# Eight layers on eight cores: keys and queries of the small-head attentions made up front, value matmuls moved back, square-root tables loaded at stage ends

## The chip, the cores and the metric

The program runs on all 8 cores of one Trainium2 chip, each core on its own batch row; no core waits for another. The metric is device microseconds (us) of the slowest core, the median of several executions. A core has five engines with queues of their own: TensorE (PE, matmuls into PSUM), VectorE (DVE), ScalarE (ACT), GpSimd (POOL) and SyncE (SP, which issues the loads here). They meet only at semaphores.

## The reference

Four attention layers against a shared context of 1601 rows alternate with four feed-forward layers, each behind a layer norm and a residual sum. The change is made in the first and the last attention, which have 16 heads of 8 columns, and, by a small edit, at the ends of the stages.

```python
x = x + _L0_xattn_ref(_layernorm(x), ctx_512, ctx_512, ...)   # 16 heads of 8
x = x + _L0_ffn_ref(_layernorm(x), ...)
x = x + _L1_xattn_ref(_layernorm(x), ctx_512, ...)
...
x = x + _L3_xattn_ref(_layernorm(x), ctx_512, ...)            # 16 heads of 8
x = x + _L3_ffn_ref(_layernorm(x), ...)

qh = (q @ Wq + bq).reshape(B, LQ, HEADS, D_K).transpose(0, 2, 1, 3)
kh = (k @ Wk + bk)...; vh = (v @ Wv + bv)...
attn = softmax(einsum('bhqd,bhkd->bhqk', qh, kh) * scale)
concat = einsum('bhqk,bhkd->bhqd', attn, vh)...
return concat @ Wo + bo
```

## The kernel before

Eight stages run one after the other: a0, f0, a1, f1, a2, f2, a3, f3. Each stage is one or more blocks; a block ends when all engines have arrived. `small_attention` is a0 and a3. Per core there are 256 queries (two halves of 128), 1601 context rows (13 tiles, 7 chunks of two tiles, the last chunk of one short tile) and 16 heads, taken in 4 groups of 4. A **unit** is one group with one half of the queries, so a stage has 8 units. Queries and keys are kept in fp16 as a high part, and a low part in other rows of the same tile, so that one matmul adds both.

For each unit the engines do the following.

- `M` (L455): 12 matmuls of 512 columns and one set of four with 65 columns give the scores a first time, for the maximum alone; DVE reduces each from PSUM (L673, L671). They run a unit ahead of the rest, through three PSUM banks.
- `MF` (L683) and `Q2` (L489): DVE forms the negated maximum, PE turns it into a row, and ACT copies it in four pieces (L588) into a row of the query tile.
- `S` (L421): scores per chunk into one of two PSUM slots; ACT takes the exponential (L559) into one of four buffers. The first `S` of a unit waits for the four copies of its `Q2`; each `S` waits until the exponential two chunks earlier has emptied its slot.
- `PV` (L441): 16 matmuls per chunk (8 in the short one) add the values into the single bank `ps_o`, and ACT takes the sum out at the end (`A`, L595).

Ahead of the units stands the **head**: layer norm, the context split, the keys of group 0 (`K`, PE L389 and L390; ACT copies the high part, L541; DVE adds the low part from PSUM, L644, the step `KD`), the queries of group 0 (`Q1`, L483; POOL lays them into the block-diagonal tile, L724, the step `QD`) and the values (`V`, L471). Keys and queries of groups 1 to 3 are made inside the units, through the same two slots that `S` uses. On the side, POOL and ACT split the expert weights of a later stage into two fp16 parts (`ExpertSplit`, the step `E`, 16 jobs through three staging buffers; 12 of the jobs round and subtract, of these ACT rounds every second one, L207, and POOL the others, L223).

The order on each engine comes from one list: every step has a time (in tiles, 13 to the unit), the list is sorted by it, and each engine works through its own steps in that order. The place of a step relative to the others is thus set by the numbers in the list alone.

A stage begins with `moments` or a layer norm: DVE's statistics, then a square root on ACT (L516, L1390, L1689, L1189, L156), which needs a table that the stage before had exchanged for another.

Of the kernel before, what the change touches and what calls it, by code (L numbers as in the profile page):

```python
# [12 lines left out]
F16 = mybir.dt.float16  # L13
# [103 lines left out]

def layer_norm(nc, g, name, ahead):
# [50 lines left out]
class ExpertSplit:  # L169

# [27 lines left out]
    def by_scalar(self, job):  # L198

        return job % 2 == 0 and len(self.jobs[job][3]) == 2  # L200
# [8 lines left out]
    def rest(self, pool, job):  # L209
# [9 lines left out]
        if self.by_scalar(job):  # L219

            pool.wait_ge(self.rounded, job // 2 + 1)
# [10 lines left out]
def small_attention(nc, g, name, w, ahead, scale, experts, first=None):  # L232
# [13 lines left out]
    with ExitStack() as c:  # L246
# [24 lines left out]
        kj, k_high, kc, vj, vf = sem("k_made"), sem("k_high"), sem("k_split"), sem("v_made"), sem("v_out")  # L271
# [19 lines left out]
        timed = []  # L291
        for h in range(2):
            timed += [(head - 1 + 0.1 * h, dict(kind="K", g=0, half=h)), (head - 0.5 + 2 * h, dict(kind="KD", g=0, half=h))]
        for k in range(len(SIXES)):
            timed.append((head + 1.2 + 2 * k, dict(kind="V", six=k)))
        for n in range(1, G):
            for h in range(2):
                when = -3.1 + 4 * h if n == 1 else 2 * KT * (n - 1) - 8 + 6 * h
                timed += [(when, dict(kind="K", g=n, half=h)), (when + 2.5, dict(kind="KD", g=n, half=h))]
        for u in range(G * QT):  # L300
# [5 lines left out]
            if f["q"] == 0:  # L306
                timed += [(window - 6, dict(kind="Q1", g=f["g"])), (window - 5.9, dict(kind="QD", g=f["g"]))]
# [17 lines left out]
        turns = [op for op in plan.steps if op["kind"] in ("S", "K", "V")]  # L325
# [49 lines left out]
        def _(pe):  # L375
# [34 lines left out]
            def emit(op):  # L410
# [96 lines left out]
        def _(act):  # L507
# [29 lines left out]
            def keys_out(op):  # L537
# [3 lines left out]
                nc.scalar.activation(k16[:, op["g"], c0:c0 + n], op["slot"][:, 0:n], ACT.Copy).then_inc(k_high, 1)  # L541
# [8 lines left out]
            def emit(op):  # L550
# [22 lines left out]
                elif k == "Q1":  # L573

                    act.wait_ge(mj, at(op, "mj"))
                    if op["g"]:

                        act.wait_ge(qb, op["g"])
                    nc.scalar.activation(qneg[:, :], op["bank"][:, 0:S], ACT.Identity, bias=bqn[:, op["g"]:op["g"] + 1],
                                         scale=g.cols[:, 9:10]).then_inc(qx, 1)  # L580
# [1891 lines left out]
```

## Time and profile before

| | us |
|---|---|
| median of 3 runs (633.02 to 634.0) | 633.47 |
| profiled execution, its own time | 634.94 |
| span of its slowest core, from first to last instruction | 633.1 |
| a0, start to the start of f0 | 137.3 |
| a3, start to the start of f3 | about 128.5 (466.0 to 594.5) |

In the profile, a time stands from the span's start; a matmul's duration includes its way through the array, so that matmuls overlap, and the step from one start to the next is what PE pays. "x2" behind a row is two instructions merged. What stands in square brackets is the idle time of the engine before the row, and what ended it. Line numbers are those of the kernel before.

### The profile page before, as it was taken

Reading aid. Unit: us, or ns where it says so; the run is one execution under the profiler, and the core shown is the slowest. Engines: PE = TensorE matmul, PEld = TensorE weight load, DVE = VectorE, ACT = ScalarE, POOL = GpSimd, SP = SyncE. Lnnn points to the kernel's source line nnn. Section 1 sums busy time; section 2 is a strip of 40 time slices with the busy share of each in tenths; the row PEclk is TensorE's granted clock in tenths of the full one; section 3 lists DMA queues with packets and bytes.
Section 4 is the critical chain, followed back from the end, with each engine's and each line's share of the span. In section 5 each row is a group of like instructions: output and inputs, shape, how many; then the busy total and the mean of one; then the engine's idle time right before and its main releaser. Section 6 shows DMA issues by size and latency. Waiting matters only on the chain. (4 is left out here: it accounts for less than half of the span.)

```text
span 633.1 us, 10362 instructions; the slowest of 8 cores (627.1 to 633.1 us)
## 1 busy us (share of the span) xinstructions
PE 481.1 (76%) x3866; PEld 241.2 (38%) x3866; DVE 356.0 (56%) x735; ACT 307.7 (49%) x520; POOL 277.2 (44%) x216
## 2 busy tenths in 40 slices
PE   1798989945744899999999733485945889899586
PEld 0333334422621345455445322133623334344254
DVE  4867667513935855655563046224645777684174
ACT  4367667741335244434444303333651777677553
POOL 3127558202700088777778900030541376591024
PEclk9979899985556999999999955565976899899799
DMA  7202110022001000000000000001010011110000
GB/s 170 77 2 58 28 51 23 6 59 47 0 0 34 1 2 1 1 1 1 1 1 2 1 11 0 1 1 57 2 54 0 3 55 39 52 39 22 1 1 9
DMA packets 10623, 14.42 MB, mean 23 GB/s; under 512 B 3451, under 2 KB 5506, under 8 KB 10446
## 3 DMA queue, kind: packets, MB, share of 16 engines
q1 hardware_dynamic: 10254, 12.94, 7.6%
q10 hardware_dynamic: 320, 0.82, 0.7%
q8 instruction: 31, 0.51, 0.3%
q14 instruction: 18, 0.15, 0.1%
HBM read 13.62 MB, written 0.13 MB: 22 GB/s over the span
## 5 line engine op out<-in xcount | busy, mean ns | idle before, releaser
L673 DVE TENSOR_REDUCE a_mx<-a_ps_m 128x1 f32<-128x512 f32 x192 | 127.0, 689 | 54.3 <-PE a_ps_m L455 53.4
L559 ACT ACTIVATE a_prob<-a_ps_s 128x1024 f32<-128x1024 f32 (+1 forms) x112 | 105.6, 961 | 47.5 <-PE a_ps_s L421 46.3
L1261 DVE TENSOR_REDUCE a_mx<-a_ps_m 128x1 f32<-128x400 f32 (+1 forms) x128 | 69.8, 571 | 41.4 <-PE a_ps_m L1146 40.1
L1209 ACT ACTIVATE a_prob<-a_ps_s 128x1024 f32<-128x1024 f32 (+1 forms) x56 | 53.5, 961 | 71.5 <-PE a_ps_s L1123 71.3
L455 PE MATMUL a_ps_m<-a_k,a_q 128*128 128x512 f16 (+1 forms) x256 | 78.7, 358 | 8.7 <-POOLq L727 5.4
L1311 POOL TENSOR_TENSOR a_sum_w<-a_sum_w,a_prob 128x1024 f32<-128x1024 f32 x32 | 75.2, 2350 | 12.5 <-ACT a_prob L1209 9.3
L421 PE MATMUL a_ps_s<-a_q,a_k 128*128 128x512 f16 (+1 forms) x208 | 66.3, 397 | 14.2 <-DVE a_k L644 13.9
L441 PE MATMUL a_ps_o<-a_prob,a_v 128*9 128x128 f32 (+1 forms) x1664 | 67.2, 279 | 0.7 <-ACT a_prob L559 0.7
L724 POOL TENSOR_TENSOR a_q<-a_qf,a_qneg 32x256 f16<-32x256 f32 x32 | 21.4, 669 | 77.9 <-ACT a_qf L581 61.4
L1135 PE MATMUL a_ps_o<-a_prob,ctx_v 128*64 128x256 f32 (+1 forms) x416 | 52.0, 387 | 0.0
L441 PEld LDWEIGHTS a_ps_o<-a_prob,a_v 128*9 128x9 f32 (+1 forms) x1664 | 35.1, 91 | 40.9 <-issue 32.5
L1307 POOL TENSOR_TENSOR a_sum_w<-a_prob 128x1024 f32<-128x1024 f32 x8 | 18.9, 2357 | 64.1 <-ACT a_prob L1209 64.1
L226 POOL TENSOR_SCALAR a_raw_w<-a_raw_w 128x512 f32<-128x512 f32 (+1 forms) x24 | 36.7, 1529 | 20.7 <-ACT f_w L207 19.1
L1146 PE MATMUL a_ps_m<-ctx_a,a_q_a 128*128 128x400 f16 (+1 forms) x128 | 41.3, 345 | 3.3 <-DVE a_mx L1261 1.6
L1123 PE MATMUL a_ps_s<-a_q_b,ctx_b 65*128 65x512 f16 (+1 forms) x104 | 39.5, 380 | 0.0
L1122 PE MATMUL a_ps_s<-a_q_a,ctx_a 128*128 128x512 f16 (+1 forms) x104 | 39.5, 379 | 0.0
L455 PEld LDWEIGHTS a_ps_m<-a_k,a_q 128*128 128x128 f16 x256 | 21.9, 100 | 44.6 <-issue 19.9
L1135 PEld LDWEIGHTS a_ps_o<-a_prob,ctx_v 128*64 128x64 f32 (+1 forms) x416 | 27.0, 136 | 22.6 <-issue 11.1
L2154 POOL TENSOR_TENSOR f_h<-f_h 128x256 f16<-128x256 f32 x33 | 22.1, 670 | 28.6 <-ACT f_h L2140 27.9
L421 PEld LDWEIGHTS a_ps_s<-a_q,a_k 128*128 128x128 f16 (+1 forms) x208 | 17.9, 102 | 33.3 <-DVE a_k L644 18.0
L229 POOL TENSOR_TENSOR f_w<-a_raw_w,f_w 128x512 f16<-128x512 f32 (+1 forms) x24 | 28.5, 1187 | 2.0
L1563 POOL TENSOR_TENSOR f_prod<-f_qkv 128x1152 f32<-128x1152 f32 x2 | 7.0, 3504 | 39.9 <-DVE f_qkv L1594 39.9
(365 smaller groups left out, 778.3 us busy)
## 6 DMA issues: line engine op xcount, KB each, us to landing
a_raw_w<-in_f_wg SPq DMA_DIRECT2D x7, 256.0 KB, 5.5
a_raw_w<-in_f_wu SPq DMA_DIRECT2D x7, 256.0 KB, 3.6
a_raw_w<-in_f_wd SPq DMA_DIRECT2D x7, 256.0 KB, 3.0
weights<-in_a_wk_a SPq DMA_DIRECT2D x2, 256.0 KB, 7.0
weights<-in_a_wq SPq DMA_DIRECT2D x2, 256.0 KB, 8.6
weights<-in_f_we SPq DMA_DIRECT2D x1, 512.0 KB
weights<-in_a_wq SPq DMA_DIRECT2D x1, 512.0 KB, 4.8
weights<-in_a_wo SPq DMA_DIRECT2D x1, 512.0 KB, 7.6
```

The costliest lines, as they stand in the source:

```text
L421: r = nc.tensor.matmul(slot[0:n, i * N:(i + 1) * N], k16[:, op["g"], t * P:t * P + n], q16[:, op["g"], :, op["q"] * P:(op["q"] + 1) * P], ...
L441: r = nc.tensor.matmul(ps_o[W * j:W * j + HV, 0:P], v[0:n, t, h0:h0 + HV], prob[0:n, m % PB, i * N + j * P:i * N + (j + 1) * P], start=t = ...
L455: r = nc.tensor.matmul(bank[:, i * n:(i + 1) * n], q16[:, op["g"], op["j"] + i, op["q"] * P:(op["q"] + 1) * P], k16[:, op["g"], k0:k0 + n] ...
L559: nc.scalar.activation(prob[0:n, m % PB, 0:width], op["slot"][0:n, 0:width], ACT.Exp).then_inc(ex, 1)
L673: nc.vector.reduce_max(mx[:, op["par"], op["j"], op["piece"]:op["piece"] + 1], bank[:, 0:n], AX.X).then_inc(mr, 1)
L1122: nc.tensor.matmul(slot[0:n, bank], g.ctx_a[:, t * P:t * P + n], q_a[:, op["par4"], :], start=True, stop=False)
L1123: r = nc.tensor.matmul(slot[0:n, bank], g.ctx_b[0:C1, t * P:t * P + n], q_b[:, op["par4"], :], start=False, stop=True)
L1135: r = nc.tensor.matmul(ps_o[DC * j:DC * j + DC, 0:S], g.ctx_v[0:n, t, :], prob[0:n, m % PB, i * N + j * S:i * N + (j + 1) * S], start=t == ...
L1146: nc.tensor.matmul(ps_m[(op["count"]["mm"] - 1) % MB][:, 0:n], q_a[:, op["par4"], q0:q0 + P], g.ctx_a[:, k0:k0 + n], start=True, stop=True ...
L1209: nc.scalar.activation(prob[0:n, m % PB, 0:width], ps_s[m % SB][0:n, 0:width], ACT.Exp).then_inc(ex, 1)
L1261: nc.vector.reduce_max(mx[:, op["q"], op["j"], op["piece"]:op["piece"] + 1], ps_m[(op["count"]["mm"] - 1) % MB][:, 0:n], AX.X).then_inc(mr, 1)
L1311: nc.gpsimd.tensor_tensor(dst, dst, prob[:, m % PB, :], ALU.add).then_inc(sp_, 1)
```

## The change

Four edits are made.

1. In a0 and a3 all queries and keys are made in the head. The keys of groups 1 to 3 go from PSUM to SBUF in full (ACT, into `kf`), and POOL splits them there in two instructions per half (`KD`). The queries of groups 1 to 3 come from three matmuls in a row (`QA`) into one slot, ACT writes them to `qf`, and POOL makes the low part and lays both out. The first maximum matmul of a stage waits for one laid-out query block instead of four. DVE splits only group 0, and in a0 prepares the weights for the values behind its second half instead of ahead of the first.
2. `PV` stands two tiles later in the list, behind one more `S`; the steps at the end of a unit move back by as much.
3. ACT rounds in all 12 expert jobs, and POOL only subtracts; the jobs start later (1.8 units instead of 0.5).
4. `root_ready`: behind the last work of ACT in a stage stands a small square root, so that its table is loaded there and not at the start of the next.

```diff
+def root_ready(nc, g):
+    nc.scalar.activation(g.root[:, :], g.cols[:, 0:1], ACT.Sqrt)
...
     def by_scalar(self, job):
-        return job % 2 == 0 and len(self.jobs[job][3]) == 2
+        return len(self.jobs[job][3]) == 2
...
+        timed += [(head - 3, dict(kind="Q1", g=0)), (head - 2.9, dict(kind="QD", g=0))]
         for h in range(2):
-            timed += [(head - 1 + 0.1 * h, dict(kind="K", g=0, half=h)), (head - 0.5 + 2 * h, dict(kind="KD", g=0, half=h))]
-        for k in range(len(SIXES)):
-            timed.append((head + 1.2 + 2 * k, dict(kind="V", six=k)))
+            timed += [(head - 1 + 0.1 * h, dict(kind="K", g=0, half=h)), (head - 0.5 + 2 * h, dict(kind="K0", half=h))]
+        timed.append((head + 0.5, dict(kind="QA")))
         for n in range(1, G):
             for h in range(2):
-                when = -3.1 + 4 * h if n == 1 else 2 * KT * (n - 1) - 8 + 6 * h
-                timed += [(when, dict(kind="K", g=n, half=h)), (when + 2.5, dict(kind="KD", g=n, half=h))]
+                timed += [(head + 1.5 + 1.4 * (2 * (n - 1) + h), dict(kind="K", g=n, half=h)), (head + 1.6 + 1.4 * (2 * (n - 1) + h), dict(kind="KD", g=n, half=h))]
+            timed.append((head + 1.7 + 1.4 * (2 * (n - 1) + 1), dict(kind="QD", g=n)))
+        for k in range(len(SIXES)):
+            timed.append((head + 9.9 + 1.4 * k, dict(kind="V", six=k)))
...
-                          (base + 2 * min(k | 1, NCH - 1) + 0.5 + 0.01 * (k % 2), dict(kind="PV", chunk=k, **f))]
-            timed.append((base + KT - 0.4, dict(kind="A", **f)))
+                          (base + 2 * min(k | 1, NCH - 1) + 2.5 + 0.01 * (k % 2), dict(kind="PV", chunk=k, **f))]
+            timed.append((base + KT + 1.9, dict(kind="A", **f)))
...
-        timed += [(KT * (0.5 + 7 * k / len(split.jobs)), dict(kind="E", job=k)) for k in range(len(split.jobs))]
+        timed += [(KT * (1.8 + 5.8 * k / len(split.jobs)), dict(kind="E", job=k)) for k in range(len(split.jobs))]
...
+                elif k == "QA":
+                    slot_free(pe, op)
+                    for n in range(1, G):
+                        r = nc.tensor.matmul(op["slot"][:, (n - 1) * S:n * S], wq[:, n, :], g.xnT[:, 0, :], start=True, stop=True)
+                    r.then_inc(qj, 1)
...
+                    nc.scalar.activation(kf[:, 2 * op["g"] - 2 + op["half"], 0:n], op["slot"][:, 0:n], ACT.Copy).then_inc(k_out, 1)
...
+                elif k == "KD":
+                    i, n = 2 * op["g"] - 2 + op["half"], HALVES[op["half"]][1]
+                    pool.wait_ge(k_out, i + 1)
...
+                    nc.gpsimd.tensor_scalar(kneg[:, 0:n], kf[:, i, 0:n], g.cols[:, 2:3], None, ALU.mult).then_inc(kn, 1)
+                    pool.wait_ge(kn, i + 1)
...
+                    nc.gpsimd.tensor_tensor(k16[:, op["g"], c0:c0 + n], kf[:, i, 0:n], kneg[:, 0:n], ALU.add).then_inc(kc, 1)
...
             plan.run(emit)
+            root_ready(nc, g)
```

PE around a unit's `Q2` (L489, L512 in the changed file), where units no longer make keys; `M` is L455 or L473, `S` L421 or L432, `PV` L441 or L452. Before:

```order
L455 MATMUL a_ps_m<-a_k,a_q 128x65 x4
L421 MATMUL a_ps_s<-a_q,a_k 128x512 x2
L455 MATMUL a_ps_m<-a_k,a_q 128x512
L489 MATMUL a_ps_m<-ident,a_negm 1x128 x4
L455 MATMUL a_ps_m<-a_k,a_q 128x512
L421 MATMUL a_ps_s<-a_q,a_k 65x512
L441 MATMUL a_ps_o<-a_prob,a_v 9x128 x8
L455 MATMUL a_ps_m<-a_k,a_q 128x512
L441 MATMUL a_ps_o<-a_prob,a_v 9x128 x8
L421 MATMUL a_ps_s<-a_q,a_k 128x512 x2
```

The last row is the next unit's first `S`. In the changed program the same place reads as follows.

```order
L473 MATMUL a_ps_m<-a_k,a_q 128x65 x4
L432 MATMUL a_ps_s<-a_q,a_k 128x512 x2
L452 MATMUL a_ps_o<-a_prob,a_v 9x128 x8
L473 MATMUL a_ps_m<-a_k,a_q 128x512
L452 MATMUL a_ps_o<-a_prob,a_v 9x128 x8
L512 MATMUL a_ps_m<-ident,a_negm 1x128 x4
L473 MATMUL a_ps_m<-a_k,a_q 128x512
L432 MATMUL a_ps_s<-a_q,a_k 65x512
L473 MATMUL a_ps_m<-a_k,a_q 128x512
L432 MATMUL a_ps_s<-a_q,a_k 128x512 x2
```

Two value sets have moved from behind `Q2` to ahead of it: between the last maximum matmul and `Q2` there is more work, between `Q2` and the next unit's first `S` less.

PE in the head of a0, from the second half of group 0's keys on; L400 and L401 are the key matmuls, L482 is `QA`. The changed program:

```order
L400 MATMUL a_ps_s<-ctx_a,a_wk_a 128x288
L401 MATMUL a_ps_s<-ctx_b,a_wk_b 128x288
L473 MATMUL a_ps_m<-a_k,a_q 128x512
L482 MATMUL a_ps_s<-xnT,weights 128x256 x3
L473 MATMUL a_ps_m<-a_k,a_q 128x512
L400 MATMUL a_ps_s<-ctx_a,a_wk_a 128x512
L401 MATMUL a_ps_s<-ctx_b,a_wk_b 128x512
```

Before, the two maximum matmuls stood next to each other there and the values (L471) followed them; now `QA` stands between them, five more key halves follow the one shown, each behind one or two maximum matmuls, and the values come last.

POOL in a0 behind its first clears: L760 lays queries out, L771 and L775 split keys, L752 makes a query's low part. The changed program:

```order
L760 TENSOR_TENSOR a_q<-a_qf,a_qneg 32x256 x4
L771 TENSOR_SCALAR a_kneg<-a_kf,cols 128x801
L775 TENSOR_TENSOR a_k<-a_kf,a_kneg 128x801
L771 TENSOR_SCALAR a_kneg<-a_kf,cols 128x800
L775 TENSOR_TENSOR a_k<-a_kf,a_kneg 128x800
L752 TENSOR_SCALAR a_qneg<-a_qf,cols 128x256
L760 TENSOR_TENSOR a_q<-a_qf,a_qneg 32x256 x4
```

The last five rows follow twice more for groups 2 and 3, and only then come the expert jobs; before, expert jobs stood right behind the query blocks of groups 0 and 1.

## Rows read from the trace of the kernel before

**Rows 1.** The page: busy time of each engine, its share of the span, instructions.
```profile
PE 481.1 (76%) x3866; PEld 241.2 (38%) x3866; DVE 356.0 (56%) x735; ACT 307.7 (49%) x520; POOL 277.2 (44%) x216
```

**Rows 2.** Busy time by window, from `Q2` to `Q2` in a0: window, length, engines, PE's clock.
```profile
29.83:45.97 16.14, 14.63 (x106) 5.71 (x107) 10.90 (x18) 9.64 (x15) 3.21 (x5) 0.68 0.00 1
...
110.88:121.32 10.44, 10.05 (x137) 4.33 (x138) 8.45 (x14) 7.63 (x13) 3.21 (x5) 1.00 0.03 8
sum 91.49, PE 83.89 PEld 35.08 DVE 65.88 ACT 62.97 POOL 50.77; mean PE 11.98 PEld 5.01 DVE 9.41 ACT 9.00 POOL 7.25
```

**Rows 3.** The same for a3's seven units: the first, and the sum.
```profile
490.81:504.75 13.94, 12.02 (x108) 4.89 (x108) 10.43 (x17) 9.50 (x15) 3.43 (x5) 0.88 0.00 1
...
sum 87.66, PE 79.58 PEld 33.77 DVE 65.48 ACT 62.70 POOL 53.54; mean PE 11.37 PEld 4.82 DVE 9.35 ACT 8.96 POOL 7.65
```

**Rows 4.** Timeline, PE in two units with keys: start, duration, instruction, idle time.
```profile
84.64 0.61 PE L421 MATMUL a_ps_s<-a_q,a_k 128*128 128x512 f16 x2 [0.96 <-DVE a_k L644]
...
91.43 0.61 PE L421 MATMUL a_ps_s<-a_q,a_k 128*128 128x512 f16 x2 [1.74 <-DVE a_k L644]
...
92.41 1.06 PE L421 MATMUL a_ps_s<-a_q,a_k 128*128 128x512 f16 x2
```

**Rows 5.** Timeline, PE around a `Q2` between units without keys.
```profile
110.32 0.38 PE L455 MATMUL a_ps_m<-a_k,a_q 128*128 128x512 f16 x1
...
110.88 0.23 PE L489 MATMUL a_ps_m<-ident,a_negm 128*1 128x128 f16 x4 [0.17 <-DVE a_negm L683]
...
111.26 0.38 PE L421 MATMUL a_ps_s<-a_q,a_k 128*65 128x512 f16 x1
...
113.01 0.61 PE L421 MATMUL a_ps_s<-a_q,a_k 128*128 128x512 f16 x2
```

**Rows 6.** Timeline, ACT's copies of a `Q2` that found ACT idle (PE began it at 490.81).
```profile
491.09 1.10 ACT L588 ACTIVATE a_q<-a_ps_m 1x128 f16<-1x128 f32 x4 [4.99 <-PE a_ps_m L489]
```

**Rows 7.** Timeline, DVE's split of group 0's keys in a0, and a later query matmul.
```profile
17.72 1.04 DVE L644 SCALAR_TENSOR_TENSOR a_k<-a_k,cols,a_ps_s 128x801 f16<-128x801 f16 x1
...
21.07 1.04 DVE L644 SCALAR_TENSOR_TENSOR a_k<-a_k,cols,a_ps_s 128x800 f16<-128x800 f16 x1
...
40.07 1.05 PE L483 MATMUL a_ps_m<-xnT,weights 128*128 128x256 f32 x2
```

**Rows 8.** Timeline, head of a3: POOL's first query blocks, PE's first maximum matmuls.
```profile
477.38 2.88 POOL L724 TENSOR_TENSOR a_q<-a_qf,a_qneg 32x256 f16<-32x256 f32 x4 [7.71 <-ACT a_qf L581]
480.36 1.04 PE L455 MATMUL a_ps_m<-a_k,a_q 128*128 128x512 f16 x2 [4.18 <-POOLq L727]
```

**Rows 9.** POOL's groups by line and form: count, busy us, mean ns, idle before.
```profile
L226 POOL TENSOR_SCALAR a_raw_w<-a_raw_w 128x512 f32<-128x512 f32 x21 | 31.3, 1489 | 20.4 <-ACT f_w L207 19.1 <-POOL a_q L724 0.6
L229 POOL TENSOR_TENSOR f_w<-a_raw_w,f_w 128x512 f16<-128x512 f32 x21 | 24.3, 1157 | 1.8
...
L724 POOL TENSOR_TENSOR a_q<-a_qf,a_qneg 32x256 f16<-32x256 f32 x32 | 21.4, 669 | 77.9 <-ACT a_qf L581 61.4 <-ACT a_qneg L579 14.2 <-issue 0.4
```

**Rows 10.** Landing of the expert loads, from their line.
```profile
DMA to landing us min/median/max: 1.7/3.4/5.7
```

**Rows 11.** DVE's groups in a3: the reductions of 512 columns.
```profile
L673 DVE TENSOR_REDUCE a_mx<-a_ps_m 128x1 f32<-128x512 f32 x96 | 63.6, 688 | 27.6 <-PE a_ps_m L455 27.2
```

**Rows 12.** Timeline, the end of a0 and the start of f0; one load inside f0.
```profile
135.26 0.28 ACT L599 ACTIVATE a_onT<-a_ps_m 128x128 f32<-128x128 f32 x1 [2.30 <-PE a_ps_m L498]
...
136.13 0.29 DVE L703 TENSOR_TENSOR x_sb<-a_ps_m,x_sb 128x128 f32<-128x128 f32 x1 [1.36 <-PE a_ps_m L501]
...
137.31 1.28 ACT L1390 ACT_TABLE_LOAD   x1 [1.77 <-PEq L72]
...
137.75 0.30 DVE L1371 BATCH_NORM_AGGREGATE mv<-f0m_stats 128x2 f32<-128x6 f32 x2
...
138.60 0.29 ACT L1390 ACTIVATE std<-mv,cols 128x2 f32<-128x2 f32 x1
...
181.80 1.28 ACT L1689 ACT_TABLE_LOAD   x1 [0.47 <-PEq L1409]
```

More of the change, by code:

```diff
@@ L219, in rest @@
         if self.by_scalar(job):
-            pool.wait_ge(self.rounded, job // 2 + 1)
+            pool.wait_ge(self.rounded, job + 1)
         else:
@@ L324, in small_attention @@
         sides = {(op["kind"], op["u"]): op for op in plan.steps if op["kind"] == "Q2"}
-        turns = [op for op in plan.steps if op["kind"] in ("S", "K", "V")]
+        turns = [op for op in plan.steps if op["kind"] in ("S", "K", "V", "QA")]
         for i, op in enumerate(turns):
@@ L333, in slot_free @@
                 engine.wait_ge(ex, at(prior, "ex"))
+            elif prior and prior["kind"] == "K" and prior["g"] == 0:
+                engine.wait_ge(k_zero, prior["half"] + 1)
             elif prior and prior["kind"] == "K":
-                engine.wait_ge(kc, 2 * prior["g"] + prior["half"] + 1)
+                engine.wait_ge(k_out, 2 * prior["g"] + prior["half"] - 1)
+            elif prior and prior["kind"] == "QA":
+                engine.wait_ge(q_out, G - 1)
             elif prior:
@@ L540, in keys_out @@
                 c0, n = HALVES[op["half"]]
-                nc.scalar.activation(k16[:, op["g"], c0:c0 + n], op["slot"][:, 0:n], ACT.Copy).then_inc(k_high, 1)
+                if op["g"] == 0:
+                    nc.scalar.activation(k16[:, 0, c0:c0 + n], op["slot"][:, 0:n], ACT.Copy).then_inc(k_high, 1)
+                else:
+                    nc.scalar.activation(kf[:, 2 * op["g"] - 2 + op["half"], 0:n], op["slot"][:, 0:n], ACT.Copy).then_inc(k_out, 1)
             if not first:
@@ L575, in emit @@
                     act.wait_ge(mj, at(op, "mj"))
[L576 to L580, printed above, removed]
-                    nc.scalar.activation(qf[:, :], op["bank"][:, 0:S], ACT.Identity, bias=bqs[:, op["g"]:op["g"] + 1],
-                                         scale=g.cols[:, 1:2]).then_inc(mf, 1)
+                    nc.scalar.activation(qneg[:, :], op["bank"][:, 0:S], ACT.Identity, bias=bqn[:, 0:1], scale=g.cols[:, 9:10]).then_inc(qx, 1)
+                    nc.scalar.activation(qf[:, 0, :], op["bank"][:, 0:S], ACT.Identity, bias=bqs[:, 0:1], scale=g.cols[:, 1:2]).then_inc(mf, 1)
+                elif k == "QA":
+                    act.wait_ge(qj, 1)
+                    for n in range(1, G):
+                        nc.scalar.activation(qf[:, n, :], op["slot"][:, (n - 1) * S:n * S], ACT.Identity, bias=bqs[:, n:n + 1],
+                                             scale=g.cols[:, 1:2]).then_inc(q_out, 1)
                 elif k == "Q2":
@@ L639, in keys_split @@
             def keys_split(op):
-                dve.wait_ge(k_high, 2 * op["g"] + op["half"] + 1)
+                dve.wait_ge(k_high, op["half"] + 1)
                 c0, n = HALVES[op["half"]]
-                part = k16[:, op["g"], c0:c0 + n]
-                nc.vector.scalar_tensor_tensor(part, part, g.cols[:, 2:3], [k["slot"] for k in turns if k["kind"] == "K" and (k["g"], k["half"]) == (op["g"], op["half"])][0][:, 0:n],
-                                               ALU.mult, ALU.add).then_inc(kc, 1)
+                part = k16[:, 0, c0:c0 + n]
+                nc.vector.scalar_tensor_tensor(part, part, g.cols[:, 2:3], turns[op["half"]]["slot"][:, 0:n], ALU.mult, ALU.add).then_inc(k_zero, 1)
             if not first:
@@ L673, in emit @@
                         nc.vector.reduce_max(mx[:, op["par"], op["j"], op["piece"]:op["piece"] + 1], bank[:, 0:n], AX.X).then_inc(mr, 1)
-                elif k == "KD":
-                    if first or op["g"]:
+                elif k == "K0":
+                    if first:
                         keys_split(op)
+                    if op["half"] == 1:
+                        values_split()
                 elif k == "MF":
@@ L944, in _ @@
             plan.run(emit)
+            root_ready(nc, g)
         @block.vector
```

48 lines of the change are left out of this document (35 added, 13 removed).

## Prediction, made before the run

> **What bounds the kernel now.** I began with the page: PE is the busiest engine, at 76% [rows 1], an average over eight stages of which the change touches two in depth. So I cut a0 and a3 into units, from one negated maximum turned on PE (`Q2`) to the next. In a0 the seven units between the first and the last `Q2` take 91.49 us [rows 2], in a3 87.66 [rows 3]. They are of two kinds. The last two of each stage make no keys: 10.44 each, with PE busy for 10.05 of it at the full clock, DVE for 8.45 and ACT for 7.63 [rows 2]. There PE is the bound; that DVE idles costs nothing. The other five make keys or queries, and the first of them takes 16.14 [rows 2]. The timeline of one shows why: PE waits 0.96, and in the next one 1.74, for DVE's split of a key half (L644), since the next scores need the slot that the split reads [rows 4]. After the longer wait a pair of score matmuls takes 1.06 instead of 0.61 [rows 4]: PE has fallen to its lower level, and over the whole first unit the granted clock is 0.68 [rows 2]. The end of the kernel lies behind all of this in one chain, so what a unit loses, the kernel loses.
>
> **Units without keys, in the new order.** PE's work is the same: as many maximum, score and value matmuls, and as many changes from one kind to another. Of the 10.44, a part is the wait for `Q2`: the maximum matmul ahead of it starts at 110.32 and needs some 0.22 (a 512-column matmul: half the 0.44 that separates pairs), `Q2` starts at 110.88; so 0.34 is waiting [rows 5]. That leaves 10.10 of PE work. In the new order two value sets stand between the last maximum matmul and `Q2`, about 2 us, and DVE has the maximum ready before: the wait goes. But another comes. The first `S` of the next unit needs ACT's four copies. With ACT idle they start 0.28 after `Q2` (490.81 to 491.09) and take 1.10 [rows 6], so `S` may start 1.43 after `Q2`, 0.05 for the semaphore included. Before, `S` came 2.13 after it (110.88 to 113.01) and did not wait [rows 5]. Now only `Q2`, two maximum matmuls and the short `S` stand between: 0.38 up to the short `S` [rows 5], then 0.22 and 0.22, 0.82 in all. PE waits **0.6**. A unit becomes 10.10 + 0.60 = **10.7**, 0.25 more than a unit without keys before. DVE (12 reductions at 0.69 [rows 11], less what they overlap) and ACT stay below it, and the banks are free in time.
>
> **All units alike.** Now units 1 to 6 of each stage make no keys: 6 x 10.7 = 64.2. Unit 0 has only four value sets in place of six and a half; a set is about 0.66, so PE needs 10.10 - 1.65 + 0.60 = 9.05, and DVE, which must reduce twelve maxima at 0.65 to 0.69 after it, about 9.4; I take 9.5 (bounds 9.05 and 10.5). In a0 ACT is still copying values at that point: 0.2 more. So a0: 9.7 + 64.2 = 73.9 for 91.49, **17.6 less**; a3: 9.5 + 64.2 = 73.7 for 87.66, **14.0 less**.
>
> **The head pays.** In a0 the first maximum matmul can start at 18.8, when the first half of the keys is split (17.72 + 1.04 [rows 7]). Behind it now stand three query matmuls, about 1.0 each at the lower level [rows 7], then the second maximum matmul at 22.2. DVE's order puts the split of the second half behind that one's reduction, and the next key half needs the slot: 22.2 + 0.6 + 0.69 + 1.04 = 24.55. Before, that split was done at 22.1 (21.07 + 1.04 [rows 7]). Then PE does six key halves (1602 columns each: 1.35 at the lower level, 0.67 at the full one, from the pairs of 1024 columns in [rows 4]), two value projections of 1728 columns, and ten maximum matmuls: with two halves at the lower level 2.7 + 2.7 + 1.5 + 2.6 = 9.5, and DVE's last reductions behind it 1.7: `Q2` at about 35.8 instead of 29.83. **6.0 more** (4.4 if all runs at the full level, 9 if none does). In a3 the first maximum matmul waits for one query block instead of four: 478.2 instead of 480.36 [rows 8]; group 0's keys are long split, and no wait stands in `QA`'s way. The same sum from there gives `Q2` at 491.6, **0.8 more** (0 to 4).
>
> **GpSimd and the expert jobs.** No row has a split of 801 columns; scaled from 512 columns [rows 9], the two instructions take 2.3 + 1.8 = 4.1 at the most and 2.65 at the least (the 512-column times unscaled). I take 4.0, near the upper end, since the columns are most of it. A group is then 8.0 for keys and 3.9 for queries (0.85 and four blocks at 0.67 [rows 9] with their semaphores), and three groups 36. By the sum of the head, the first key half lies in SBUF at about 27 in a0 and 484.3 in a3. So group 1 is ready at 496 in a3, needed at 501; groups 2 and 3 have over 10 us to spare. But the jobs queue behind: POOL is free at about 63 in a0 and 520 in a3. ACT rounds the fourth job into the first staging buffer again, and that buffer waits for POOL's first job (1.49 + 1.16 [rows 9]) and a load of 3.4 to 5.7 [rows 10]: in a3 it is there at 526 to 528, and ACT asks for it at 525. ACT stands for 1 to 3 us, of which PE's slots hide about 0.7. I count 0.3 in a0 and 2.0 in a3 (0 to 4 together), and 0.5 in each for ACT's six more roundings.
>
> **The end of a stage** loses the interleaving: the first `S` of the last unit waits, as above, with nothing beside it. Followed through, the last `A` comes 0.6 later in each stage: **1.2**.
>
> **Roots.** At the start of f0 the table load takes 137.31 to 138.59, DVE's moments are ready at 138.05, and the root starts at 138.60: 0.52 can go [rows 12]. Six more starts read alike (0.36 to 0.53), and inside f0 the load is alone on the way (181.80 [rows 12]), where 0.86 can go before the transposed rows become the limit: together **4.2**. Against it, at the ends of a0 and a3 ACT's last copy ends at 135.54; a load and a small root behind it end at 137.04, 0.6 after DVE's last sum (136.42 [rows 12]). If the block waits for them, 1.2 comes back: **3.0** net (4.2 if not). In f0, a1, f1, a2 and f2 ACT has nothing else to do at that place. The Trainium skill speaks against this edit: "ScalarE: Activation LUTs", section "What ACT_TABLE_LOAD costs", adds a drain of some 1380 ns to each load of 1283. By the page the ends of a0 and a3 would be some 1.4 later each, and the sum 2.8 worse. By that rule the trace does not go: here the root follows its load at once [rows 12].
>
> **Sum**: a0 -17.6 + 6.0 + 0.3 + 0.5 + 0.6 = -10.2; a3 -14.0 + 0.8 + 2.0 + 0.5 + 0.6 = -10.1; roots -3.0; in all **-23.3**. From the profiled execution's own 634.94 (1.8 above its span) that is 611.6; the median of the runs shown lies 1.5 lower, so I say **610**. Its own range, from the head (-1.6 to +3, and -0.8 to +3.2), the jobs (-2.3 to +1.7) and unit 0 (-0.9 to +2): the roots (-1.2): 603 to 620.
>
> **Rivals.**
> *The wait behind `Q2` is hidden* (chance 0.2): if the next unit's copies start sooner than I reckon, twelve units lose 0.6 less each: 7.2, so 603. Against it: the copies alone take 1.10 [rows 6] and PE's cover is 0.82.
> *GpSimd or the head is the new bound* (0.15): POOL's work ahead of the first job is 36 us a stage; if its splits cost more than in proportion, the jobs stall ACT several times, and with the head at the lower level (3 + 3.2) the time is 616 to 626. For it: POOL was never this far ahead of a need before.
> *PE falls to its lower level in the loop* (0.05), the rival on the other side. A unit's matmuls at the lower level cost about double (1.06 for 0.61 [rows 4]): some 7 us more per unit. From four slow units of sixteen on, the kernel is slower than before; with six, 610 + 42 = 652. For it: after 1.74 of waiting the level fell; against it: after 0.96 it did not [rows 4], and my wait is 0.6. Of this the Trainium skill, "TensorE: Matmul & The Clock Gate", section "The HAM clock gate", says that idling brings the half rate back and sustained work lifts it; the rows agree that it was the long wait that did it.
> *The units gain nothing* (0.03), because they are bound by something that I do not see: then head, jobs, ends and roots remain, 634 to 639. Against it: the units without keys run at 10.44 already.
> My forecast has the remaining 0.57. Range for 8 in 10: **600 to 622**. It leaves out the last two rivals and the outer ends of the others. About 0.2% is what a measurement of this kernel can tell from no change: faster 0.92, same 0.02, slower 0.06.
>
> **What would show it.** Right: seven units of 10.6 to 10.8 between `Q2`s with PE waiting some 0.6 for ACT's copies ahead of every unit's first scores, and no wait for `Q2` itself; no L644 in the loop; the first `Q2` of a0 near 36 and of a3 near 491 less what is saved before; POOL's key pairs near 4.0; one stall of ACT at the fourth expert job; square roots that start as soon as the moments are there. Wrong: units at 10.1 (no wait), units above 11.5 (jobs, or the clock), the first `Q2` of a0 beyond 39, or stage ends that wait for ACT's table load by more than 0.6.

## Result, and the profile after

The changed kernel takes 612.44 us where the kernel before takes 633.74 in the same rounds (medians of all runs). The ratio is 0.9646, with a 95% interval of 0.9603 to 0.9689; it is taken between the means of the runs in which no die ran at a lower clock, and so leaves out one run of the changed kernel, of 649.88. Measured once more beside the experiments it is 0.9635 (0.9612 to 0.9658). A step of 0.001 in such a ratio is 0.63 us. The forecast was 610, the range 600 to 622.

The profiled execution (own time 611.92) has core 2 as its slowest, with a span of 610.1 where before it was core 4 with 633.1. The first row of the page, against [rows 1], shows where engines changed load: POOL took over the key splits (277.2 to 311.3 busy), DVE lost them (356.0 to 344.0).

```profile
PE 471.5 (77%) x3866; PEld 241.1 (40%) x3866; DVE 344.0 (56%) x723; ACT 314.4 (52%) x534; POOL 311.3 (51%) x234
```

That page says little about the order. The windows from `Q2` to `Q2` do (window, length, then the busy time of PE, PEld, DVE, ACT and POOL, and PE's granted clock); first a0's, which answer to [rows 2]:

```profile
35.13:44.99 9.86, 8.74 (x97) 3.65 (x100) 9.27 (x16) 7.08 (x11) 9.02 (x8) 1.00 0.01 2
...
55.63:66.28 10.65, 10.17 (x145) 4.42 (x137) 8.50 (x15) 8.72 (x15) 9.96 (x10) 1.00 0.01 2
...
98.28:108.53 10.25, 9.77 (x144) 4.35 (x133) 8.15 (x14) 7.82 (x13) 5.61 (x7) 1.00 0.07 13
sum 73.40, PE 69.35 PEld 30.06 DVE 59.90 ACT 58.88 POOL 59.20; mean PE 9.91 PEld 4.29 DVE 8.56 ACT 8.41 POOL 8.46
```

The seven units take 73.40 for 91.49, and the five between the first and the last are alike within 0.04; PE is busy for 10.17 of 10.65. Of the 18.1, 14.5 are PE's busy time (83.89 to 69.35: the key and query matmuls have gone to the head, and the granted clock of the whole stretch is 1.00 where it was 0.91), the rest is idle time. What PE waited for in these seven units, before and after (total, times, longest):

```profile
PE a_ps_s L421 <- DVE a_k L644: 6.7, 5, 1.7
...
PE a_ps_s L432 <- ACT a_q L615: 3.5, 7, 0.5
```

The waits for DVE's key splits are gone, in a3 too (7.2 there); the seven for ACT's copies are new. In a3, which answers to [rows 3], two of them are longer:

```profile
489.95:500.60 10.65, 10.18 (x146) 4.41 (x137) 8.50 (x15) 7.75 (x12) 9.90 (x9) 1.00 0.01 2
...
511.25:522.54 11.29, 10.34 (x146) 4.34 (x137) 8.49 (x15) 8.21 (x14) 10.96 (x9) 1.00 0.28 80
522.54:534.44 11.90, 10.16 (x145) 4.41 (x137) 8.49 (x15) 10.32 (x16) 9.06 (x8) 1.00 0.32 94
...
sum 74.66, PE 69.36 PEld 30.08 DVE 58.93 ACT 59.10 POOL 62.66; mean PE 9.91 PEld 4.30 DVE 8.42 ACT 8.44 POOL 8.95
```

What stands around a `Q2` (L512) now, in the timeline of PE and ACT, answers to [rows 5] and [rows 6]:

```profile
97.83 0.62 PE L452 MATMUL a_ps_o<-a_prob,a_v 128*9 128x128 f32 x16
...
98.28 0.24 PE L512 MATMUL a_ps_m<-ident,a_negm 128*1 128x128 f16 x4
...
98.58 1.10 ACT L615 ACTIVATE a_q<-a_ps_m 1x128 f16<-1x128 f32 x4 [0.36 <-PE a_ps_m L512]
98.67 0.38 PE L432 MATMUL a_ps_s<-a_q,a_k 128*65 128x512 f16 x1
...
99.75 0.61 PE L432 MATMUL a_ps_s<-a_q,a_k 128*128 128x512 f16 x2 [0.48 <-ACT a_q L615]
```

`Q2` follows the value set without a wait (only the first of a stage, behind the head, still waits 0.55 for DVE), and the first scores of the next unit start 1.47 after it, 0.48 of that in waiting for ACT's copies.

The 23.0 us between the two slowest cores come from these parts, measured in each trace by the first `Q2` of a0 and a3, the last one, and the square root at the start of each stage (the medians of eight cores do not add up exactly):

| part | forecast | slowest cores | median of eight cores |
|---|---|---|---|
| a0, up to the first `Q2` | +6.0 | 29.83 to 35.13: +5.3 | 28.87 to 34.31: +5.4 |
| a0, seven units | -17.6 + 0.3 + 0.5 | 91.49 to 73.40: -18.1 | 88.48 to 73.25: -15.2 |
| a0, last `Q2` to f0's root | +0.6 + 0.1 | 17.28 to 17.44: +0.2 | 17.29 to 17.43: +0.1 |
| f0 | -1.4 | 61.09 to 61.89: +0.8 | 60.94 to 61.86: +0.9 |
| a1, f1, a2, f2 | -1.8 | 267.5 to 268.2: +0.7 | 267.5 to 267.1: -0.4 |
| a3, root to the first `Q2` | +0.8 | 23.61 to 24.59: +1.0 | 23.62 to 23.90: +0.3 |
| a3, seven units | -14.0 + 2.0 + 0.5 | 87.66 to 74.66: -13.0 | 87.68 to 74.32: -13.4 |
| a3, last `Q2` to f3's root | +0.6 + 0.1 | 17.33 to 17.42: +0.1 | +0.1 |

### The profile page after: what moved, and what is told of

Same layout as the page of the kernel before. It is cut to its first block and busy times, and to the rows that moved or that the text cites. A ratio compares the mean times of both kernels' runs of the same rounds, so it can differ in the third digit from the quotient of the medians.

```text
span 610.1 us, 10377 instructions; the slowest of 8 cores (603.0 to 610.1 us)
## 1 busy us (share of the span) xinstructions
PE 471.5 (77%) x3866; PEld 241.1 (40%) x3866; DVE 344.0 (56%) x723; ACT 314.4 (52%) x534; POOL 311.3 (51%) x234
## 5 line engine op out<-in xcount | busy, mean ns | idle before, releaser
L473 PE MATMUL a_ps_m<-a_k,a_q 128*128 128x512 f16 (+1 forms) x256 | 74.9, 345 | 3.4 <-POOL a_q L760 1.9
L432 PE MATMUL a_ps_s<-a_q,a_k 128*128 128x512 f16 (+1 forms) x208 | 63.5, 381 | 10.4 <-ACT a_q L615 9.9
L452 PE MATMUL a_ps_o<-a_prob,a_v 128*9 128x128 f32 (+1 forms) x1664 | 64.2, 274 | 0.0
L452 PEld LDWEIGHTS a_ps_o<-a_prob,a_v 128*9 128x9 f32 (+1 forms) x1664 | 35.5, 90 | 34.7 <-issue 27.9
L473 PEld LDWEIGHTS a_ps_m<-a_k,a_q 128*128 128x128 f16 x256 | 22.9, 98 | 37.2 <-issue 15.5
L771 POOL TENSOR_SCALAR a_kneg<-a_kf,cols 128x801 f16<-128x801 f32 (+1 forms) x12 | 27.5, 2292 | 13.5 <-ACT a_kf L567 11.3
L760 POOL TENSOR_TENSOR a_q<-a_qf,a_qneg 32x256 f16<-32x256 f32 x32 | 21.3, 665 | 18.7 <-ACT a_qf L603 16.3
L432 PEld LDWEIGHTS a_ps_s<-a_q,a_k 128*128 128x128 f16 (+1 forms) x208 | 17.0, 101 | 28.6 <-ACT a_q L615 16.9
```

Of the source, the lines that this page charges most:

```text
L432: r = nc.tensor.matmul(slot[0:n, i * N:(i + 1) * N], k16[:, op["g"], t * P:t * P + n], q16[:, op["g"], :, op["q"] * P:(op["q"] + 1) * P], ...
L452: r = nc.tensor.matmul(ps_o[W * j:W * j + HV, 0:P], v[0:n, t, h0:h0 + HV], prob[0:n, m % PB, i * N + j * P:i * N + (j + 1) * P], start=t = ...
L473: r = nc.tensor.matmul(bank[:, i * n:(i + 1) * n], q16[:, op["g"], op["j"] + i, op["q"] * P:(op["q"] + 1) * P], k16[:, op["g"], k0:k0 + n] ...
```

## The experiments

All were timed in five rounds beside the kernel before; the ratio in each is to that kernel, and the changed kernel's is 0.9646 and 0.9635, so that a difference from it is given from the one to the other. Each ratio has an interval of some 0.0023 to either side, so a difference of two is known to about 0.003, or 2 us; what is smaller rests on the traces, which are of one run each.

**The changed kernel again**, as a base.

> The changed kernel itself once more, beside the kernel before in more rounds, as the base for the others: ratio 0.963 to 0.967 if the first measurement holds.

It took 612.67, ratio 0.9635 (0.9612 to 0.9658). It held.

**The value matmuls back at their old place.**

```
-  (base + 2 * min(k | 1, NCH - 1) + 2.5 + 0.01 * (k % 2), dict(kind="PV", ...))]
+  (base + 2 * min(k | 1, NCH - 1) + 0.5 + 0.01 * (k % 2), dict(kind="PV", ...))]
-  timed.append((base + KT + 1.9, dict(kind="A", **f)))
+  timed.append((base + KT - 0.4, dict(kind="A", **f)))     # T, W, O 2 earlier
```

> The changed kernel with the value matmuls at their old place in the list (behind the pair's own second score, the accumulator's copy and what follows 2 earlier), keys, queries, POOL's splits and roots as changed. By the prediction's sum this move cost time: 0.25 in each of units 1 to 6 (10.45 for 10.70), 0.6 at each stage's end, and gave 0.95 in unit 0, so undoing it gains 2.3 us: some 610 for the changed kernel's 612.4. Rival, from the trace after: the ends did not grow and unit 0 is shorter by 1.2 (9.27 for 10.45), which just pays for six units that are 0.2 longer; then undoing it changes the time by less than 0.5 us. Third: the move is what lets the units run at one length, and without it the wait for the turned maximum returns larger than 0.34 in every unit; then 3 us or more slower than the changed kernel.

Measured: 609.45, ratio 0.9598 (0.9575 to 0.9620), some 2.4 to 3.0 us less than the changed kernel. Units that no expert job stalls are 10.44 (one in each stage 10.54), the seven units together 72.7 in a0 and 73.4 in a3 (73.3 and 74.3 in the changed kernel; medians of eight cores). So the move cost time, as the sum had it, though the units show only 1.4 of it; that it is what lets the units run alike is refuted. But the rival was right about where: the ends are as long with the move as without, and unit 0 is 9.39 without it (9.27 with it, on most cores), so the move gave hardly anything there.

**Without the roots**, and **the roots alone** on the kernel before. The edit stands at all seven places of the root; the second run adds the same roots to the kernel before.

```
             plan.run(emit)
-            root_ready(nc, g)
```

> The changed kernel without the early square roots at the stage ends. By the prediction's sum it is 3.0 us slower than the changed kernel, some 615.4: 0.5 at the start of each stage but f0 and f3, 0.86 inside f0. Rival, from the traces of all cores: inside f0 the roots let PE begin the expert products 0.7 earlier, at a moment when its level has not yet risen, and on five of eight cores the second four of them then take 3.6 instead of 2.0; f0 is 61.9 there for 60.9 before. Then without the roots f0 is back at about 60.9 on nearly every core, PE's second set there takes 2.0, and the whole differs from the changed kernel by less than 1 us in either direction.

> The kernel before with the early square roots alone. By the prediction 3.0 us faster than the kernel before (ratio 0.9953), 0.5 at the starts of five stages and 0.86 inside f0, nothing at the ends of a0 and a3. Rival: taking the roots out of the changed kernel cost only some 1.3 us, since the stages between lose or win 1.8 to 2.3 on a core by the moment at which PE's level rises; then here too 1 to 2 us (0.997 to 0.9985), with f0 0.9 shorter on cores whose second set of expert products takes 2.0, and no shorter on the others.

Without them: 612.98, ratio 0.9666 (0.9644 to 0.9689), 1.3 to 2.0 us slower than the changed kernel, which by itself is not clear of the noise. Alone: 634.0 for 634.65, ratio 0.9979 (0.9961 to 0.9997), 1.3 us faster. So the roots are worth some 1.3, not 3.0. The rival for the first run fails in its reason: f0 did not come back to 60.9. It is 60.5 and 60.8 on two cores and 62.3 to 62.7 on six; in the changed kernel it is 59.9 to 60.1 on three and 61.9 to 62.1 on five. At either length the roots give some 0.6 from root to root: 0.40 at a1's start, and inside f0 the 0.2 to 0.35 that are left, where 0.86 was forecast. Which of the two lengths a core has is another matter, and the roots do not decide it. PE's rows in f0, the two sets of expert products, first on core 2 of the changed kernel, then on its core 4:

```profile
170.91 3.76 PE L1730 MATMUL f0b_ps_e<-weights,f0b_zT 128*128 128x512 f32 x4
...
175.99 3.61 PE L1730 MATMUL f0b_ps_e<-weights,f0b_zT 128*128 128x512 f32 x4
```

```profile
169.77 3.76 PE L1730 MATMUL f0b_ps_e<-weights,f0b_zT 128*128 128x512 f32 x4
...
174.63 1.97 PE L1730 MATMUL f0b_ps_e<-weights,f0b_zT 128*128 128x512 f32 x4
```

PE's level (the lower or the full clock) rises between the two sets or after them: the trace's records of the granted clock have the rise at 173.67 on core 4 and at 179.32 on core 2. That is worth 1.6 to 1.8. Before the change it rose in time on seven cores of eight, in the changed kernel on three (three again the second time), with the roots alone on seven, without them on two. So it goes with the rest of the change, and it is why f0 became 0.9 longer where the roots make it shorter; what in the change does it is not shown. a2 has such a step too (32.2 or 34.5).

**Four staging buffers.**

```
-    PARTS, RAW, MOST = 4, 3, 5
+    PARTS, RAW, MOST = 4, 4, 5
```

> The changed kernel with four staging buffers for the expert weights in place of three. By the prediction ACT's stall at the expert jobs is what lengthens two units of a3 (11.3 and 11.9 for 10.65 on the slowest core): ACT's rounding of jobs 3 and 5 waits 1.6 and 1.1 for a load that could not start before POOL had freed its buffer. With a fourth buffer those loads start earlier, all a3 units are 10.65, and the time is 1.3 to 2 us less, some 610.6. Rival: the stall only takes the place of another wait (POOL's own work, or the roundings themselves on ACT), and the two units stay above 11.2: same time as the changed kernel.

The rows it is aimed at, ACT and PE in a3 of the changed kernel:

```profile
516.02 0.74 ACT L212 ACTIVATE f_w<-a_raw_w 128x640 f16<-128x640 f32 x1 [1.60 <-DMA a_raw_w<-in_f_wg]
...
522.69 0.63 ACT L212 ACTIVATE f_w<-a_raw_w 128x512 f16<-128x512 f32 x1 [1.11 <-DMA a_raw_w<-in_f_wu]
...
524.13 1.09 ACT L615 ACTIVATE a_q<-a_ps_m 1x128 f16<-1x128 f32 x4
...
525.27 0.61 PE L432 MATMUL a_ps_s<-a_q,a_k 128*128 128x512 f16 x2 [1.74 <-ACT a_q L615]
...
527.46 0.61 PE L432 MATMUL a_ps_s<-a_q,a_k 128*128 128x512 f16 x2
```

ACT stands at the fourth and the sixth job for a load; the second stall pushes its copies of `Q2` back, and PE waits 1.74 for them. With four buffers the same two units, and all seven, in the windows of core 3:

```profile
512.39:523.07 10.68, 10.16 (x146) 4.42 (x137) 8.50 (x15) 9.29 (x16) 10.35 (x8) 1.00 0.27 77
523.07:533.75 10.68, 10.16 (x146) 4.40 (x137) 8.49 (x15) 9.25 (x15) 10.19 (x9) 1.00 0.36 106
481.83:554.66 72.83, 69.18 (x918) 30.15 (x919) 58.93 (x98) 59.15 (x95) 63.12 (x52) 1.00 0.14 40
```

610.93, ratio 0.9612 (0.9586 to 0.9638): 1.5 to 2.2 less, and the seven units of a3 take 72.8 on all eight cores where they took 73.7 to 76.7. No rounding waits for a load any more, on any core: the stall is what was paid, and no other wait took its place. What ACT's roundings cost by themselves is left in these rows: 0.03 a unit.

**One value set behind `Q2`.**

```
-  ... + 2.5 + 0.01 * (k % 2), dict(kind="PV", ...))]
+  ... + 2.5 + 1.9 * (k == 3) + 0.01 * (k % 2), dict(kind="PV", ...))]
```

> The changed kernel with one of the two value sets that stand ahead of the turned maximum moved behind it, ahead of the next unit's first scores. If the 0.6 that PE waits in each unit for ACT's four copies is pure waiting, as the prediction has it, the set (0.53) fills it, and the other set still covers the wait for the maximum: units of 10.1 to 10.15, 14 of them 0.5 shorter, 7 us less than the changed kernel: some 605.5. Rival: the wait for the maximum comes back in its place (0.3 to 0.5, as before the change), and the units stay at 10.4 to 10.6: 0 to 3 us less.

PE and ACT around a `Q2` of this kernel (core 2):

```profile
94.05 0.62 PE L452 MATMUL a_ps_o<-a_prob,a_v 128*9 128x128 f32 x16
...
94.98 0.23 PE L512 MATMUL a_ps_m<-ident,a_negm 128*1 128x128 f16 x4
...
95.26 1.10 ACT L615 ACTIVATE a_q<-a_ps_m 1x128 f16<-1x128 f32 x4
...
95.68 0.62 PE L452 MATMUL a_ps_o<-a_prob,a_v 128*9 128x128 f32 x16
...
96.46 0.59 PE L432 MATMUL a_ps_s<-a_q,a_k 128*128 128x512 f16 x2
```

Both waits are gone, and units without expert jobs take 10.25: 0.4 less, so most of the wait was pure, and the 10.1 of the forecast was 0.15 too low. But the time is 609.05, ratio 0.9600 (0.9578 to 0.9622), 2.2 to 2.9 less instead of 7. The shorter units reach the jobs earlier, POOL does not: in a0 the first unit with jobs is 11.0 to 12.25, in a3 two of them are 11.2 to 12.25, on all cores. The stall took a good half of the gain; some of the 7 was never there, since the last unit of a stage is 10.26 with and without the edit and each stage's end becomes 0.27 longer (17.43 to 17.70).

**Both together.** No new edit.

> One value set behind the turned maximum, and four staging buffers. With a set between alone the units without expert jobs were 10.25 and those with jobs up to 12.25; if these two are the buffers' doing, all are 10.25 now: seven units 70.5 in a0 and a3 (73.2 and 74.3 in the changed kernel), the ends 0.27 longer each: 6 us less than the changed kernel, some 606.3. Rival: at 10.25 ACT and POOL no longer keep up with the jobs (fourteen roundings, POOL 2.7 a job), and units 3 and 4 stay above 11: 3 us less only, no better than a set between alone.

606.61, ratio 0.9541 (0.9511 to 0.9570), 6.0 to 6.7 less. a3's seven take 71.26, not 70.5: two units with jobs stay at 10.68. The trace shows what holds them there, though no run tries it: right ahead of the exponential that comes before the copies, ACT rounds for 0.62, the copies start 0.75 after `Q2` instead of 0.28, and PE waits 0.26 for them (core 4).

**The queries later in the head.**

```
-  ..., (head - 0.5 + 2 * h, dict(kind="K0", half=h))]
-  timed.append((head + 0.5, dict(kind="QA")))
+  ..., (head - 0.5 + 0.1 * h, dict(kind="K0", half=h))]
+  timed.append((head + 3, dict(kind="QA")))
```

> The changed kernel with the other groups' queries (three matmuls of 0.92 at the lower level) moved behind the two key halves of group 1, and DVE's split of group 0's second half ahead of the first maximum. By the prediction the queries ahead of the second maximum matmul are what makes the head long: PE held by them from 18.11 to 20.66, then 1.83 of waiting for DVE's split that stands behind that matmul's reduction. Without that the first turned maximum of a0 comes 2 to 4 us earlier, the time is as much less (some 609.5), and a3, where no split stands in the way, stays. Rival: the head is PE's own work at the lower level, and the queries only change places with the keys; then at most the 1.83 goes or nothing, because another wait (DVE's reductions, which all move behind the split) takes its place.

The head of a0 in the changed kernel: maximum matmuls (L473), the queries (L482), DVE's split of the second half (L672), the next key half (L400).

```profile
17.73 0.58 PE L473 MATMUL a_ps_m<-a_k,a_q 128*128 128x512 f16 x1 [0.78 <-DVE a_k L672]
18.11 2.77 PE L482 MATMUL a_ps_s<-xnT,weights 128*128 128x256 f32 x6
...
20.66 0.63 PE L473 MATMUL a_ps_m<-a_k,a_q 128*128 128x512 f16 x1
...
21.94 1.04 DVE L672 SCALAR_TENSOR_TENSOR a_k<-a_k,cols,a_ps_s 128x800 f16<-128x800 f16 x1
...
23.13 0.58 PE L400 MATMUL a_ps_s<-ctx_a,a_wk_a 128*128 128x512 f16 x1 [1.83 <-DVE a_k L672]
```

And with the queries later (core 4):

```profile
17.71 1.01 PE L473 MATMUL a_ps_m<-a_k,a_q 128*128 128x512 f16 x2 [0.78 <-DVE a_k L672]
17.84 1.05 DVE L672 SCALAR_TENSOR_TENSOR a_k<-a_k,cols,a_ps_s 128x800 f16<-128x800 f16 x1 [0.28 <-ACT a_k L565]
18.51 0.63 PE L400 MATMUL a_ps_s<-ctx_a,a_wk_a 128*128 128x512 f16 x1
...
21.47 1.46 PE L482 MATMUL a_ps_s<-xnT,weights 128*128 128x256 f32 x6
```

The next key half starts 4.6 earlier. The edit moves two things, the queries and DVE's second split, and they were not tried apart. PE is at its full level when it comes to the queries, which take 1.46 instead of 2.77. The first `Q2` of a0 is at 31.7 for 34.3 (medians). The time is 605.89, ratio 0.9539 (0.9515 to 0.9563), 6 to 7 less than the changed kernel, where 2 to 4 were expected. 1.5 of the rest is the job stall, which no longer lengthens a unit of a3 (72.8 there with three buffers): POOL gets the first key half sooner, and begins the jobs in a3 1.9 nearer to the stage's root (51.7 behind it for 53.6, medians). Against it, the first `Q2` of a3 comes 0.5 later (24.4 behind the root for 23.9), which the expectation put at nothing. The rest stands only in that the eight cores end closer together (600 to 604.5 for 603 to 610), their levels in f0 and a2 falling out well; it is not shown to be the edit's.

**All together**, and in a0 and a3 the root ahead of ACT's last copy.

```
                 elif k == "W":
+                    if op["u"] == G * QT - 1:
+                        root_ready(nc, g)
...
             plan.run(emit)
-            root_ready(nc, g)
```

> A set between, four buffers, the queries later, and in a0 and a3 the root ahead of ACT's last copy, where ACT waits 2.30 for PE anyway. The last edit by itself: the block's end no longer waits for the late root, 0.6 in each of a0 and a3: 1.2 us. If the parts add up, 6 + 2 to 4 + 1.2 less than the changed kernel, some 602. Rival: PE, which is busy from end to end of the units now, falls to its lower level in other stages at other moments, and f0 or f2 takes back 1 to 2 us: some 604.

604.03, ratio 0.9504 (0.9479 to 0.9529): 8 to 9 less than the changed kernel, and the fastest of all. The load fills ACT's wait for PE, on core 7 at the end of a0:

```profile
115.36 1.28 ACT L121 ACT_TABLE_LOAD   x1
116.66 0.20 ACT L121 ACTIVATE root<-cols 128x1 f32<-128x1 f32 x1
117.64 0.28 ACT L628 ACTIVATE a_onT<-a_ps_m 128x128 f32<-128x128 f32 x1 [0.79 <-PE a_ps_m L521]
```

From DVE's last sum to the next stage's root it takes 1.70 on all eight cores, at both stage ends, where the changed kernel has 2.28 on most: the 0.6. The parts do not quite add up: the rival's 604 came, but by a2 and not by f0 or f2, with 34.5 on five of eight cores for 32.2.

**The keys and queries in the head alone.**

> The kernel before with all keys and queries made in the head and split by POOL (and ACT rounding every expert job), without the move of the value matmuls and without the roots. The prediction gives this part -18 - 4.6 = some -22.6 us and the two others +2.3 and -3.0: so 0.7 slower than the changed kernel, 613.1. Measured parts, if they add: without the move 3.0 less, without the roots 1.3 more: 1.7 us less than the changed kernel, some 610.7. Rival: the parts need each other (keys in the head without the values behind the next scores leave the wait for the turned maximum open), and it is slower than the changed kernel by 3 or more.

Undone are the move and the roots, as above; ACT's roundings and the later jobs stay in, and no run takes them apart. 611.77, ratio 0.9634 (0.9608 to 0.9660): 23.2 us of gain, within the noise all that the whole change has. The value move takes away about what the roots give.

## Why the prediction was right

The sum was -23.3; the slowest cores of the two profiles differ by 23.0, the medians by 21.3. The mechanism came as told: no split in the loop, a new wait for ACT's copies, a longer head, one stall. That the sum is so close is partly luck: on the slowest cores a0 and a3 gained 4.4 more than forecast (the units 1.3 and 1.5, the ends 1.1, a0's head 0.7, less 0.2 in a3's), and f0 to f2, forecast at -3.2, lost 1.5. The 17.6 was moreover read on the core with the longest seven units of eight (85.9 to 91.5); on the median core a0's units gained 15.2. Point by point:

**Units.** Forecast 10.7 with 0.6 of waiting for ACT's copies, and no wait for `Q2`: measured 10.65 with 0.48. Two small errors offset here: PE's work is 10.25 and not 10.10, since the forecast took 0.34 as the old wait for `Q2` where its own row shows 0.17 [rows 5], and PE's cover behind `Q2` is 0.99 and not 0.82. Unit 0 was to be 9.7 and 9.5: 9.86 and 9.26 (in a0 9.27 on five of eight cores). A value set there was put at 0.66; in the units without keys it takes 0.56. That the move of the value matmuls is a loss against units without keys before was right, and shown by undoing it. That its sum of 2.3 agrees with the 2.4 to 3.0 measured is luck: by the traces it costs 0.1 to 0.2 in five units of a stage, gives 0.2 in the last and 0.1 in unit 0 (forecast 0.95), and nothing at the ends. The step on the stage ends was wrong: "the last `A` comes 0.6 later in each stage". It comes no later; the ends are 0.1 longer (17.43 for 17.30 and 17.34), and that is the root (17.35 without it).

**The head.** +6.0 and +0.8 forecast; +5.3 and +1.0 measured (+0.3 in a3 on the other cores). The cause as told, queries ahead of the second maximum matmul and DVE's split behind it, stands in the rows above (key half at 23.13, forecast 24.55) and goes when the order does. From there to `Q2` it took 12.0 for 11.25: three and a half of the six key halves ran at the lower level, where two were forecast.

**GpSimd and jobs.** A pair of splits was costed at 4.0. In the timeline of POOL it reads:

```profile
25.61 2.31 POOL L771 TENSOR_SCALAR a_kneg<-a_kf,cols 128x801 f16<-128x801 f32 x1 [7.59 <-ACT a_kf L567]
28.00 1.70 POOL L775 TENSOR_TENSOR a_k<-a_kf,a_kneg 128x801 f16<-128x801 f32 x1
...
62.74 1.49 POOL L231 TENSOR_SCALAR a_raw_w<-a_raw_w 128x512 f32<-128x512 f32 x1 [0.20 <-POOL a_q L760]
```

That is 4.01 a pair, and the first job begins at 62.74 (forecast 63). The stall at the fourth job came, 1.60, and a second at the sixth that I had not named; together 1.9 in a3 on the slowest core, for 2.0. The 0.5 a stage for ACT's six more roundings was wrong: 0.03 a unit, as long as PE waits for the copies anyway (with a set between, the 0.26 above).

**Roots.** The mis-sized term: 3.0 forecast, 1.3 measured (0.2 to 2.5). Each step at a stage's start reads as forecast, at the end of a0 too, which answers to [rows 12]:

```profile
122.52 0.28 ACT L626 ACTIVATE a_onT<-a_ps_m 128x128 f32<-128x128 f32 x1 [2.30 <-PE a_ps_m L521]
122.81 1.28 ACT L121 ACT_TABLE_LOAD   x1
...
123.39 0.29 DVE L730 TENSOR_TENSOR x_sb<-a_ps_m,x_sb 128x128 f32<-128x128 f32 x1 [1.36 <-PE a_ps_m L524]
124.11 0.20 ACT L121 ACTIVATE root<-cols 128x1 f32<-128x1 f32 x1
...
125.23 0.49 DVE L1417 BATCH_NORM_STATS2 f0m_stats<-x_sb 128x6 f32<-128x128 f32 x2 [1.54 <-PEq L72]
...
125.97 0.30 ACT L1440 ACTIVATE std<-mv,cols 128x2 f32<-128x2 f32 x1 [1.66 <-DVE mv L1421]
```

DVE's last sum ends at 123.68, the root at 124.31, and DVE begins the next stage 1.55 after its sum where it was 0.92: the block waits for the root, 0.63. From the sum to `std` it is 2.29 for 2.18, so nothing is won here, as told. In f1 the root comes 0.53 sooner after the sum (1.58 for 2.11), but from there to the stage's own last sum it takes 28.05 for 27.53: something else sets that stage, and the gain at its start is lost. a2 and f2 together took 66.0 on six cores before and take 65.8 to 66.0 on seven after: no gain either. The step that failed is that each of these starts lay on the chain; I had read only the first microsecond behind each. What stays by the traces is 0.40 at a1's start, the 0.2 to 0.35 inside f0 (0.86 forecast), and 0.5 of the 1.9 that the starts of f1, a2, f2 and a3 give by themselves: from a1's last sum to a3's root it is 97.1 where it was 97.6, on cores where a2 has not its longer form. The drain of the Trainium skill ("ScalarE: Activation LUTs", "What ACT_TABLE_LOAD costs") did not show: 122.80 to 122.81 ahead of the load, 124.09 to 124.11 behind it.

**The rivals.** The wait behind `Q2` was not hidden, but one set moved hides it. GpSimd is not the bound, apart from the stall. The fall of PE's level in the loop, which I gave 0.05, came on one core (core 6, in a3), where ACT's stall made PE wait longest:

```profile
519.39 0.61 PE L432 MATMUL a_ps_s<-a_q,a_k 128*128 128x512 f16 x2 [2.01 <-ACT a_q L615]
...
522.63 1.03 PE L432 MATMUL a_ps_s<-a_q,a_k 128*128 128x512 f16 x2
```

That unit took 13.65, and two cores had such a one in the second profile (13.75 and 13.53). It came only with the stall, not with the 0.5 of every unit, and with four buffers no core has it.

## What to carry to other kernels

When one wait is moved, look for two short ones that share a cover: of two independent sets, one ahead of an operation and one behind it hid both waits here (10.25), where both on one side hid only one (10.44 with both behind, 10.65 with both ahead). A gain in a loop can run into a supplier that keeps its own pace; put the buffer in first, or the stall eats much of the gain. And an early start of a stage is worth something only if the stage's own chain begins there: read the stage to its end before counting it.

## What the runs showed of the hardware

The granted clock of a window does not tell the head's level: in the changed kernel it reads 1.00 over these 6 us, yet 512 columns of a key half stand 0.43 apart in them (25.27 to 25.70), and 0.22 behind them (30.09 to 30.31). The trace's records of the clock begin only at 29.14 on this core, with the full level, and a stretch ahead of the first record reads 1.00. The durations tell it, and they change at 29.2. The window, and two rows of PE's timeline from it:

```profile
23.13:29.20 6.07, 6.07 (x18) 2.53 (x19) 2.64 (x6) 2.27 (x3) 3.51 (x2) 1.00 0.00 0
...
25.27 0.63 PE L401 MATMUL a_ps_s<-ctx_b,a_wk_b 66*128 66x512 f16 x1
25.70 0.45 PE L400 MATMUL a_ps_s<-ctx_a,a_wk_a 128*128 128x288 f16 x1
```

A wait of 1.74 let the level fall before the change [rows 4]; 1.74 on core 2 after it did not (the pair at 527.46, 2.2 later, still takes 0.61), and 2.01 on core 6 did. The length of the wait alone does not decide it, and the prediction's one case of 1.74 said less than it seemed: on the eight cores of the kernel before, PE waits 1.74 for a split 32 times in the units of a0 and a3, and the records have the lower level behind 15 of them. Behind waits of up to 1.53 there it never fell. What puts PE's rise in f0 ahead of its second set on some cores and behind it on others stays open; it moves a core by up to 2 us between kernels that differ elsewhere. The Trainium skill ("TensorE: Matmul & The Clock Gate", "The HAM clock gate") says that what watches PE's activity runs free of the program, so that the moment of the rise varies from run to run; with that the f0 rows agree: of the changed kernel's two profiles the first has the early rise on cores 4, 6 and 7, the second on cores 0, 2 and 4.
